# Two graph layers on eight cores: fp32 keys for groups 0 and 1, group 0 shared by two engines, casting DMAs for y's keys

## The diff under test

Group 1 gets fp32 keys and group 5 fp32 values. In group 0, tiles 0 and 1 are centred, squared and scaled to queries by VectorE, tiles 2 and 3 by ScalarE, and the factor 64 moves into the copies of the queries. The fp16 high halves of y's transposed keys come by DMAs on GpSimd's queue that cast from fp32 in DRAM, in place of ScalarE's copies. The squares of x groups 3, 4 and 5 move from VectorE to ScalarE. The tables of beats change throughout, the order of the loads among them. The diff, cut to its core:

```diff
 SPLIT_FROM = (12, 20)
 F32_STEPS = (16, 17, 20, 31)
-F32_KEYS = (0,)
-F32_VALUES = (0, 1, 2, 3, 4)
+F32_KEYS = (0, 1)
+F32_VALUES = (0, 1, 2, 3, 4, 5)
+CAST_KEYS = (0, 1, 2, 3, 4, 5, 6, 7)
+CAST_VALUES = ()
...
 SCALAR_AT = dict(
-    square_x=[None, None, None, None, None, None, None, None],
-    split_x=[None, None, None, None, None, 37, 52, 61],
+    square_x=[None, None, None, 31, 38, 42, None, None],
+    split_x=[None, None, None, None, None, None, 51, 57],
...
-    split_yT=[-45, -42, 76, 123, 124, 145, 163, 172],
-    square_y=[None, None, 122, 124, 134, 142, 150, 164],
+    split_yT=[None, None, None, None, None, None, None, None],
+    square_y=[None, None, 123, 142, 142, 175, 185, 212],
...
 VECTOR_AT = dict(
-    low_keys=[None, -15, -12, 5, 12, None, None, None],
+    low_keys=[None, None, 3, 12, 37, 44, None, None],
-    square_x=[None, -41, -3, 10, 24, 28, 38, 54],
-    low_x=[None, None, None, None, None, 22, 29, 44],
+    square_x=[None, -15, -12, None, None, None, 46, 49],
+    low_x=[None, None, None, None, None, None, 45, 47],
-    low=[None, None, None, None, None, None, None, None, 72, 79, 82, None, None, 111, 117, 122, None, None, 150,
-        167, None, 177, 186, 198, 198, 220, 220, 229, 229, 244, 244, None],
+    low=[None, None, None, None, None, None, None, None, None, 77, 83, None, None, None, 118, 122, None, None,
+        149, 165, None, 168, 182, 206, 209, 217, 229, 238, 239, 243, 244, None],
...
 POOL_AT = dict(
+    cast_yT=[-29, 31, 31, 91, 100, 125, 157, 159],
...
 DMA_AT = dict(
-    x=[None, 34, 36, 62, 62, 62, 73, 90],
-    adj=[115, 116, 140, 146, 178, 181, 190, 197],
-    w=[-37],
-    y=[183, 213, 239, 240, 280, 283, 283, 299],
-    yT=[72, 99, 159, 207, 215, 246, 282, 295],
+    x=[None, -46, -32, -28, -23, -13, -7, -7],
+    adj=[-20, 33, 94, 109, 156, 172, 174, 174],
+    w=[214],
+    y=[127, 202, 236, 247, 277, 288, 290, 296],
+    yT=[30, 185, 202, 207, 221, 260, 273, 298],
 )
...
+    yT_high = lambda g: ((yT_hi_in[g], 16) if g in CAST_KEYS
+                         else (yT_hi, sum(k not in CAST_KEYS for k in range(g + 1))))
...
             def scores(i):
...
-                    pe.wait_ge(yT_hi, g + 1)
+                    pe.wait_ge(*yT_high(g))
...
         @block.scalar
...
+            def centre_0():
+                act.wait_ge(x0_shift, 1)
+                for t in range(HALF, GT):
+                    last = nc.scalar.activation(rows[:, t, 0:D], x_res[:, t, :], ACT.Relu, bias=shift[:, t:t + 1])
+                last.then_inc(x0_h_act, 1)
+                act.wait_ge(x0_h_act, 1)
+                for t in range(HALF, GT):
+                    last = nc.scalar.activation(squares_a[:, t, :], rows[:, t, 0:D], ACT.Square,
+                                                accum_out=ss[0][:, t:t + 1])
+                last.then_inc(x0_ss_act, 1)
+
+            def make_q0():
+                act.wait_ge(x_inv, 1)
+                act.wait_ge(x0_h_act, 1)
+                for t in range(HALF, GT):
+                    last = nc.scalar.activation(q_f[:, t, :], rows[:, t, 0:D], ACT.Copy, scale=inv[:, t:t + 1])
+                last.then_inc(q0_f_act, 1)
...
             def copy_q0():
-                nc.scalar.activation(q32_T[:, :], T[1][:, :], ACT.Copy).then_inc(q0_ready, 1)
+                nc.scalar.activation(q32_T[:, :], T[1][:, :], ACT.Copy, scale=UNIT).then_inc(q0_ready, 1)
...
             nc.scalar.activation(warm[:, :], shift_col[:, :], ACT.Tanh)
+            centre_0()
             copy_keys(0)
+            make_q0()
...
         @block.vector
...
             def centre_0():
-                for t in range(GT):
+                nc.vector.tensor_scalar(shift[:, HALF:GT], mv[:, HALF:GT, 0], -1.0, None, ALU.mult).then_inc(x0_shift, 1)
+                for t in range(HALF):
...
             def square_x(g):
-                for u in range(GT):
+                for u in range(GT if g else HALF):
...
             def make_q0():
-                nc.vector.tensor_scalar(q_len[:, 0, :], inv[:, 0:SUB], UNIT, None, ALU.mult).then_inc(q0_len, 1)
-                dve.wait_ge(q0_len, 1)
-                for u in range(SUB):
-                    last = nc.vector.tensor_scalar(q_f[:, u, :], rows[:, u, 0:D], 0.0, q_len[:, 0, u:u + 1], ALU.max,
-                                                   ALU.mult)
+                for u in range(HALF):
+                    last = nc.vector.tensor_scalar(q_f[:, u, :], rows[:, u, 0:D], inv[:, u:u + 1], None, ALU.mult)
...
         @block.gpsimd
...
+            def cast_yT(g):
+                pool.dma_start(keys[1][:, 0, cols(g)], yT[g]).then_inc(yT_hi_in[g], 16)
```

More of the change, by code:

```diff
@@ L49 @@
     warm=[],
[L50 to L55, removed]
+    turn_keys=[None, 6, 10, 22, 39, 51, 63, 72],
+    turn_att=[108, 139],
+    project=[118, 139],
+    turn_q1=[126, 159],
+    products=[25, 43, 48, 54, 54, 58, 74, 83, 94, 103, 103, 118, 124, 124, 126, 133, 157, 157, 168, 190, 200,
+        206, 211, 220, 236, 239, 278, 278, 288, 291, 299, 299],
@@ L56 @@
 )
 SCALAR_AT = dict(
-    square_x=[None, None, None, None, None, None, None, None],
-    rectify_x=[None, None, -8, None, None, None, None, None],
-    split_x=[None, None, None, None, None, 37, 52, 61],
[L62 to L65, removed]
-        None, None, None, None, None, None, None, None, None, None],
-    split_yT=[-45, -42, 76, 123, 124, 145, 163, 172],
@@ L68 @@
-    split_yv=[83, 91, 96, 120, 188, 188, 200, 267],
-    square_y=[None, None, 122, 124, 134, 142, 150, 164],
[L70 to L73, removed]
+    square_x=[None, None, None, 31, 38, 42, None, None],
+    rectify_x=[None, None, -16, None, None, None, None, None],
+    split_x=[None, None, None, None, None, None, 51, 57],
+    copy_q0=[-70],
+    split_q0=[-46],
+    copy_keys=[None, 1, 15, 21, 42, 45, 61, 67],
+    exps=[7, 15, 22, 36, 40, 47, 54, 63, 72, 72, 86, 95, 101, 118, 119, 121, None, None, None, None, None, None,
+        None, None, None, None, None, None, None, None, None, None],
@@ L74 @@
+    split_yT=[None, None, None, None, None, None, None, None],
+    split_yv=[88, 95, 121, 121, 127, 158, 220, 232],
+    square_y=[None, None, 123, 142, 142, 175, 185, 212],
+    copy_att=[96, 128],
+    copy_att_T=[101, 132],
+    split_q1=[122, 156],
+    values_0=[-70],
 )
 VECTOR_AT = dict(
-    low_keys=[None, -15, -12, 5, 12, None, None, None],
[L78 to L81, removed]
@@ L82 @@
-    mean_x=[None, -69, -68, -50, -25, -15, 5, 20],
-    var_x=[-70, -68, -58, -32, -14, -1, 6, 26],
-    norm_x=[None, -58, -55, -12, -1, 4, 25, 38],
-    square_x=[None, -41, -3, 10, 24, 28, 38, 54],
-    low_x=[None, None, None, None, None, 22, 29, 44],
-    scale_x=[-24, -5, 4, 22, 28, 40, 53, 71],
-    sum_y=[62, 83, None, None, None, None, None, None],
-    max_y=[97, 115, 124, 129, 132, 135, 150, 165],
-    low=[None, None, None, None, None, None, None, None, 72, 79, 82, None, None, 111, 117, 122, None, None, 150,
-        167, None, 177, 186, 198, 198, 220, 220, 229, 229, 244, 244, None],
@@ L92 @@
[L92 to L103, removed]
+    low_keys=[None, None, 3, 12, 37, 44, None, None],
+    low_yT=[56, 87, 92, 124, 127, 140, 168, 184],
+    low_yv=[89, 89, 126, 127, 131, 189, 221, 246],
+    low_q0=[-34],
+    stats_x=[None, -70, -59, -56, -12, 0, 10, 12],
@@ new lines @@
+    mean_x=[None, -66, -55, -44, -10, 11, 11, 25],
+    var_x=[-68, -60, -51, -25, -5, 12, 26, 31],
+    norm_x=[None, -47, -46, -11, 5, 23, 33, 40],
+    square_x=[None, -15, -12, None, None, None, 46, 49],
+    low_x=[None, None, None, None, None, None, 45, 47],
+    scale_x=[-42, -2, 2, 23, 42, 46, 50, 56],
+    sum_y=[53, 92, None, None, None, None, None, None],
+    max_y=[57, 123, 128, 135, 138, 172, 205, 212],
+    low=[None, None, None, None, None, None, None, None, None, 77, 83, None, None, None, 118, 122, None, None,
+        149, 165, None, 168, 182, 206, 209, 217, 229, 238, 239, 243, 244, None],
@@ L104 @@
+    sum_1=[91, 132],
+    residual=[97, 132],
+    stats_1=[97, 133],
+    mean_1=[100, 133],
+    square_1=[101, 135],
+    max_1=[104, 136],
+    make_q1=[118, 140],
+    low_q1=[121, 144],
+    half_1=[117, 145],
+    base_1=[137, 265],
+    centre_1=[100, 133],
+    var_1=[101, 134],
     make_q0=[-63],
+    take_b=[-53],
+    take_bias=[-5],
 )
 POOL_AT = dict(
-    rstd_x=[-59, -59, -47, -47, -30, -30, -8, 55],
-    inv_x=[-61, -37, -24, 11, 34, 68, 82, 83],
-    inv_y=[83, 149, 163, 180, 237, 238, 274, 279],
@@ L111 @@
-    rstd_1=[173, 260],
-    len_1=[116, 219],
+    cast_yT=[-29, 31, 31, 91, 100, 125, 157, 159],
+    cast_yv=[None, None, None, None, None, None, None, None],
+    rstd_x=[-49, -49, -49, -49, -30, -18, 18, 29],
+    inv_x=[-58, -48, -42, -24, -11, 26, 70, 70],
+    inv_y=[121, 181, 203, 225, 277, 299, 299, 299],
+    rstd_1=[125, 263],
+    len_1=[152, 257],
 )
 DMA_AT = dict(
-    x=[None, 34, 36, 62, 62, 62, 73, 90],
-    adj=[115, 116, 140, 146, 178, 181, 190, 197],
-    w=[-37],
-    y=[183, 213, 239, 240, 280, 283, 283, 299],
```

(59 more changed lines are left out.)

## What the kernel has to compute

```python
h = maximum(layernorm(x), 0)                    # x: 4096 x 128
# layer 0: cosine scores of h with itself, softmax under adj, product with h, projection
A = h @ h.T / (|h| |h|.T) * b
A = exp(tanh(A / 8) * 8) * adj                  # adj: 4096 x 4096
x = x + (A / sum(A)) @ h @ W.T + bias
# layer 1: cosine scores of the new h with y, softmax under adj, product with y
h = maximum(layernorm(x), 0)
P = softmax(cos(h, y) + (1 - adj) * -1e10)      # y: 4096 x 128
out = x + 0.5 * (P @ y) + 0.5 * h
```

## Where the time went without the edit

| | |
|---|---|
| times of three runs, us | 126.74, 129.39, 132.9 (median 129.39) |
| profiled execution, own time, us | 126.28 |
| its span on the slowest core, us | 124.6 (the cores: 122.3 to 124.6) |
| busy, us: TensorE / VectorE / ScalarE / GpSimd | 104.2 / 111.3 / 91.2 / 37.4 |
| granted TensorE clock, all cores | 0.997 to 1.0 |
| DMA, HBM read | 14.75 MB |

### Its profile

One profiled execution on the slowest core, in us unless ns is written; L12 is line 12 of the kernel. 1 busy time (PEld: TensorE's weight loads), 2 busy tenths in 40 slices (PEclk: granted clock), 3 DMA queues, 4 the chain that ended last, 5 costly groups with the idle time before them and its releaser, 6 DMA issues.

```text
span 124.6 us, 3432 instructions; the slowest of 8 cores (122.3 to 124.6 us)
## 1 busy us (share of the span) xinstructions
PE 104.2 (84%) x1030; PEld 88.0 (71%) x1030; DVE 111.3 (89%) x330; ACT 91.2 (73%) x213; POOL 37.4 (30%) x42
## 2 busy tenths in 40 slices
PE   0051499789999999999799597979989999999990
PEld 0031335367899999999699596869879966769990
DVE  0678999999999999999999697699999998999952
ACT  2211787999999899999996999599989564455200
POOL 5036328325336514000117243279840000000000
DMA  2698999999999965000005207900000000000002
GB/s 59 125 252 246 302 289 315 347 306 323 358 265 260 307 169 158 0 5 0 0 8 168 84 3 165 249 14 0 3 5 0 5 0 0 5 0 0 5 0 84
DMA packets 10965, 15.22 MB, mean 122 GB/s; under 512 B 579, under 2 KB 8900, under 8 KB 9924
## 3 DMA queue, kind: packets, MB, share of 16 engines
q1 hardware_dynamic: 10512, 14.62, 40.9%
q10 hardware_dynamic: 436, 0.39, 0.9%
HBM read 14.75 MB, written 0.26 MB: 120 GB/s over the span
## 4 chain that ended last, share of the span: by engine, by line
PE 60%; ACT 13%; DVE 10%; DMA 8%; issue 6%; SPq 1%; DVEq 1%; ACTq 0%
PE O L450 17%; PE S L417 9%; PE S L418 8%; PE S L419 8%; PE O L455 5%; PE O L459 5%; PE O L457 5%; DMA rows<-x_keys 5%; ACT squares_y L570 4%; ACT wts L592 4%; DVE stats_x L670 3%; DMA rows<-y_keys 3%; ACT keys L558 2%; DVE rows L692 2%; PE T L375 1%
## 5 line engine op out<-in xcount | busy, mean ns | idle before, releaser
L798 DVE TENSOR_TENSOR wts<-adj,wts 128x1024 f32<-128x1024 f32 x32 | 38.8, 1217 | 1.5 <-ACT wts L599 0.9
L417 PE MATMUL S<-q_T,keys 128*128 128x256 f16 (+1 forms) x100 | 29.4, 294 | 3.3 <-ACT keys L558 1.1
L592 ACT ACTIVATE wts<-S,key_scale 128x256 f32<-128x256 f32 (+1 forms) x52 | 23.3, 532 | 9.6 <-PE S L419 8.0
L419 PE MATMUL S<-q_T,keys 128*128 128x256 f16 (+1 forms) x100 | 29.4, 294 | 0.0
L418 PE MATMUL S<-q_T,keys 128*128 128x256 f16 (+1 forms) x100 | 29.4, 294 | 0.0
L450 PE MATMUL O<-rows,wts 128*128 128x129 f32 x224 | 27.4, 276 | 0.0
L450 PEld LDWEIGHTS O<-rows,wts 128*128 128x128 f32 x224 | 26.1, 191 | 0.3
L459 PE MATMUL O<-vals,wts_lo 128*128 128x129 f16 x144 | 25.3, 219 | 0.0
L455 PE MATMUL O<-vals,wts 128*128 128x129 f16 x144 | 25.3, 221 | 0.0
L457 PE MATMUL O<-vals,wts 128*128 128x128 f16 x144 | 25.3, 218 | 0.0
L585 ACT ACTIVATE wts<-S,key_scale 128x256 f32<-128x256 f32 (+1 forms) x52 | 23.3, 535 | 1.0 <-PE S L407 0.7
(11 more groups left out here) (87 smaller groups left out, 134.5 us busy)
## 6 DMA issues: line engine op xcount, KB each, us to landing
adj<-adjT SPq DMA_DIRECT2D x8, 1024.0 KB, 13.9
y_T<-yT SPq DMA_DIRECT2D x8, 256.0 KB, 6.3
rows<-y_keys SPq DMA_DIRECT2D x8, 256.0 KB, 5.3
rows<-x_keys SPq DMA_DIRECT2D x7, 256.0 KB, 6.8
out<-x_res ACTq DMA_DIRECT2D x2, 128.0 KB, 1.8
x_res<-x_own SPq DMA_DIRECT2D x1, 128.0 KB, 2.7
x_res<-x_own ACTq DMA_DIRECT2D x1, 128.0 KB, 3.2
w_T<-WT SPq DMA_DIRECT2D x1, 64.0 KB, 3.1
```

The costliest lines, as they stand in the source:

```text
L417: nc.tensor.matmul(o, k[:, 0, :], q[:, 0, :], start=True, stop=False)
L419: last = nc.tensor.matmul(o, k[:, 1, :], q[:, 0, :], start=False, stop=True)
L592: last = nc.scalar.activation(e[:, c], S[i % 2][:, c], ACT.Exp, scale=key_scale[1][:, t0 + j:t0 + j + 1])
L798: nc.vector.tensor_tensor(w, adj[:, t0:t0 + n, u0 * P:(u0 + un) * P], w, ALU.mult).then_inc(wts_ready, 1)
```

## Timing with the edit

Faster: a run takes 3.7% less time than it did.

The changed kernel took 122.4 us (median; 121.5 to 123.4), the kernel before 128.2 us (126.7 to 132.9). The ratio, which leaves disturbed runs out, is 0.963, interval 0.953 to 0.972, about 4.7 us less. The profiled execution took 121.53 us with a span of 119.9 us, against 126.28 and 124.6.

The account below looks back on a forecast made before the run. It took VectorE to bound the start, three nearly full engines the rest of layer 0, and waits through ScalarE layer 1: -2 + 1.7 - 2 = -2.3 us from 126.3, near 124, stated as 124.8 us, range 121.8 to 128.8.

Parts of the forecast that it names:

- the first term: Start: sharing group 0 (about 1.3 us) and group 1's fp32 keys (0.66 us) take about 2 us off VectorE, which carries the chain.
- the third: Layer 1: five casts of some 0.57 us leave ScalarE between 70 and 91 us, about 3 us, of which 2 counted.
- The step that VectorE carries the start and ScalarE has idle time for its share: First 23 us: VectorE, busy 17.7, carries the chain; sharing group 0 takes about 1.3 us from it, for which ScalarE has time.
- The step that fp32 scores for group 1 cost TensorE about 1 us where it is full: Rest of layer 0: fp32 scores take 1.88 us for two tiles against 1.3 for fp16, adding about 1 us on TensorE.
- The step that 1.7 us are given back, so that layer 0 ends where it did: Rest of layer 0: VectorE's relief mostly lands on full engines; 1.7 us lost, so layer 0 ends about where it did.
- The step that five casts taken off ScalarE in layer 1 are worth 2 us: Layer 1, 70 to 91 us: casts on ScalarE's chain leave, about 3 us; TensorE and VectorE, 90% busy, limit it to 2.
- The rival: Loads of x time the start, no gain; ScalarE's squares and TensorE's dearer steps add 3 us: about 129; over 2% slower: 0.17.
- Its other half: Where both are full, ScalarE's extra squares delay the exponentials while TensorE's dearer steps fill the same stretch, adding 3 us.

## Looking back

### Why the prediction came out as it did

The forecast was 124.8 us, faster, with 121.8 to 128.8 us as its range; 122.4 was measured. It was a sum of three terms, -2 us at the start, +1.7 in the rest of layer 0, -2 in layer 1. The mask is VectorE's multiplication of a step's weights by the adjacency, one in each of the 32 steps. By how much earlier the masks come, the three terms measured -5.7, +2.1 and -1.2. Side and range held, but the number owes something to luck: the first term was too small by 3.7 us, the third too large by 0.8 the other way, and several of the reasons behind them were wrong.

**The main cause: the first mask comes 5.7 us earlier (24.5 to 18.8 us), and most of that is order.** The start term counted what leaves VectorE (half of group 0's operations and one subtraction). What moved more was the order in which operations that both kernels have are issued. With the changed order, but group 0 on VectorE alone, fp16 keys for group 1, the squares on VectorE and the casts on ScalarE, the first mask came at 20.0 us, 4.5 of the 5.7 us. With every operation as before, the order of the start and of the first six steps changed, and of the loads only W's, it came at 20.7, 3.8 of the 5.7. In the kernel before, the queries waited on VectorE behind the statistics of two later groups, and the first scores behind a second copy of the queries and a transpose. VectorE made the key scale only at 18.6 us, behind its work for later groups, which would have held up earlier scores; and the exponential of step 0 stood behind the tanh of step 1. Three of these places put back in the changed kernel (the copies of the queries swapped, group 1 transposed ahead of the first scores, group 2's statistics ahead of the queries) made it 3.0 us slower (ratio 0.987 against 0.963), the largest loss of any one thing that was put back. The tables of beats were in the diff: the step that failed was to price the moved operations and not read the moved places.

What the order is worth in the whole time has no single number. Alone, the order put back costs 3.0 us, the casts on ScalarE 2.7, fp16 keys for group 1 2.0, group 0 undivided 1.2. Together that is more than the 4.7 us gained, so these prices don't add. Whether order alone, with no operation moved, would shorten the whole time stays open: both kernels that tried the full order stalled later through their own placement (133.6 and 135.5 us), and part of the order in the kernel before made it 1.2% slower.

**The step that VectorE carries the start and ScalarE has idle time for its share.** ScalarE had the time: its busy time in the first 23 us rose from 11.0 to 15.3 us, and with group 0 undivided the kernel was slower. But two of ScalarE's operations take 0.69 us and four of VectorE's 0.88, so the division doesn't give the forecast's 1.3 us. The first scores came 0.4 us later with group 0 undivided, the first mask 0.7.

**The step that fp32 scores for group 1 cost TensorE about 1 us where it is full.** The price was about right: the scores of a step start 0.22 us apart in fp16, six of them 1.3 us, against 1.72 us in fp32, so that two steps cost 0.9 us. The sign of the whole was wrong. With fp16 keys for group 1 alone the changed kernel was about 2.0 us slower (0.978 against 0.963; masks 1.6 us late from step 3 on). The fp16 halves need a subtraction on VectorE, the busiest engine, and TensorE waited 1.4 to 2.2 us for it. The forecast counted the subtraction's 0.66 us and not this wait. It holds for the place the subtraction had there, behind other work of VectorE; an earlier place was not tried.

**The step that 1.7 us are given back, so that layer 0 ends where it did.** About 2 us were given back, but from a lead of 5.7, so layer 0's last mask came 3.7 us early (68.9 to 65.2 us; the forecast put the end of layer 0 at 60). What the prediction put into that term (group 5, squares on ScalarE) isn't confirmed piece by piece: the test of group 5's values stalled and the squares weren't tried alone. The 1.7 was also a choice, not the sum of the costs named with it, so that its nearness to 2 says little.

**The step that five casts taken off ScalarE in layer 1 are worth 2 us.** Layer 1 as a whole won 1.2 us by the masks and 1.0 by TensorE's busy time still to come, between 75 and 90 us. With the casts put back on ScalarE the kernel was 2.7 us slower, but most of that loss was there at the end of layer 0, and only 0.6 to 1.3 us of it came in layer 1. Casts do stand on the chain of waits before and none does after, so the reading of the chain was right and its price too high. The casts' worth isn't additive: with group 0 undivided as well the loss was 2.2 us, not 3.9.

**The rival** had the loads of x timing the start, so that nothing is won there. They did so only in part: in the kernel before VectorE waited up to 0.68 us for the rows of group 1, on four of the eight cores, ahead of the queries. With x's loads left as they were and only the order of the start changed, the first mask still came 3.8 us earlier. Its other half, ScalarE's extra squares delaying the exponentials, wasn't tried alone; it didn't turn the result.

### What to carry to other kernels

When a change rewrites an order of issue, follow the first tile's path through both orders, engine by engine, and ask at each what stands in front of it: here key scale, query copy and first exponential were each behind work for later tiles. Moving one of them alone can be worth nothing: with the query copies moved and the key scale left, the kernel was 1.2% slower. And a low half that another engine must deliver costs its waits besides its own time: 1.4 us of waiting for a subtraction of 0.7, to save 0.9 us of TensorE's work.

### What the runs showed of the hardware

A stall on TensorE cost more than itself. TensorE waited 5.8 us for a transposed group. In the 3 us from 40.2 us on, behind that wait, its granted clock was 0.50, in the next 3.2 us 0.67, and from 46.4 us on 1.00. 32 passes of fp32 products took 6.25 us there; they take 3.74 in the changed kernel. The clock has two levels, 1.2 and 2.4 GHz, of which an average shows the mix. The Trainium skill, "TensorE: Matmul & The Clock Gate", section "What's actually happening", says that the array runs at half clock when idle or cold; these rows agree.

At the start the granted clock doesn't show this. The first four fp32 score passes of the changed kernel took 3.75 us and the next four 1.88, on the same shapes, with 1.00 as the granted clock of both stretches; TensorE had been busy for 2.9 of the 11.8 us ahead of them. In the kernel before, where the first scores start 3.8 us later (slowest cores), the first four took 2.86 us. So part of what an earlier start wins goes to slower first scores.

The casting DMAs moved 1.05 MB as software descriptors, GpSimd spending 0.58 us on the issue of one (median; 0.54 to 0.71) and the data landing a median of 7.5 us after the issue; no wait for them is among the larger ones. The Trainium skill, "DMA: Bandwidth & Descriptors", section "SWDGE vs HWDGE vs iDMA", says that these descriptors are built by GpSimd's cores, which the issue time on that engine fits.

The transfers also stood nearly still (3 GB/s) from 27 to 30 us, since SyncE waited there for the products that free the buffer of y's first group, with four blocks of the adjacency behind it. No mask waited for a block.
